# Projection of a sequence kernel: the memory's layers multiplied into the weights on the chip, values stored without their ones and spread by GpSimd

**Profile.** How to read it: one execution, slowest core, us unless ns; L and a number is a source line. 1 busy time by engine, 2 the same in 40 slices (tenths; PEclk the granted TensorE clock), 3 DMA queues, 4 the chain that set the end, 5 groups by cost and what they waited for, 6 DMA issues and landing times. The chain is left out here.

```text
span 2700.5 us, 41447 instructions
## 1 busy us (share of the span) xinstructions
PE 2508.2 (93%) x14606; PEld 1572.5 (58%) x14606; DVE 1738.1 (64%) x3522; ACT 1556.7 (58%) x2211; POOL 206.7 (8%) x302
## 2 busy tenths in 40 slices
PE   7999999999999999999999999998989999999998
PEld 4557864333333333333333333988878888888886
DVE  3556567888888888888888884777752434234342
ACT  3335524666766676676667678675654444344442
POOL 4221000000000000000000013000000000000000
PEclk9999987999999999999999999999999999999999
DMA  4558871110111110111111011211122000000000
GB/s 162 202 208 282 292 269 55 62 37 31 63 62 63 59 62 28 41 63 63 63 59 63 16 53 45 69 54 61 40 103 85 24 24 21 3 23 23 23 16 8
DMA packets 105007, 201.10 MB, mean 74 GB/s; under 512 B 10338, under 2 KB 56674, under 8 KB 96482
## 3 DMA queue, kind: packets, MB, share of 16 engines
q1 hardware_dynamic: 104868, 199.31, 21.0%
HBM read 114.84 MB, written 83.90 MB: 74 GB/s over the span
## 5 line engine op out<-in xcount | busy, mean ns | idle before, releaser
L1427 ACT ACTIVATE probs<-ps 128x1024 f32<-128x1024 f32 (+3 forms) x960 | 847.7, 936 | 336.4 <-PE ps L1074 336.1
L1768 DVE TENSOR_REDUCE cmax<-ps 128x1 f32<-128x512 f32 (+4 forms) x1408 | 726.9, 569 | 140.3 <-PE ps L1037 136.1
L1037 PE MATMUL ps<-k_stack,q_stack 64*128 64x512 f32 (+4 forms) x1920 | 616.8, 450 | 91.2 <-DVE cmax L1765 63.6
L1037 PEld LDWEIGHTS ps<-k_stack,q_stack 64*128 64x128 f32 x1920 | 283.9, 188 | 615.4 <-DVE cmax L1768 399.6
L1091 PE MATMUL ps<-probs,v_aug 128*32 128x512 f32 (+3 forms) x3840 | 472.2, 564 | 0.1
L1765 DVE CUSTOM_DVE_ANT_0 masked<-ps,mask_qk 128x512 bf16<-128x512 f32 x512 | 332.6, 687 | 70.0 <-PE ps L1037 68.5
L1074 PE MATMUL ps<-q_stack,k_stack 64*128 64x512 f32 (+2 forms) x1920 | 327.5, 393 | 14.4 <-ACT neg_row L1417 8.1
L1239 PE MATMUL ps<-a_hi,ffw_rest 128*128 128x512 f32 x640 | 252.0, 394 | 0.3 <-PEq L1266 0.3
L1593 ACT ACTIVATE full<-ps,cols 128x512 f32<-128x512 f32 x128 | 88.3, 690 | 281.5 <-PE ps L1239 281.5
L1239 PE MATMUL ps<-a_lo,ffw_rest 128*128 128x512 f32 x640 | 249.1, 389 | 0.0
L1074 PEld LDWEIGHTS ps<-q_stack,k_stack 64*128 64x128 f32 x1920 | 188.2, 186 | 80.6 <-ACT probs L1427 40.6
(11 more groups left out here) (224 smaller groups left out, 3108.7 us busy)
## 6 DMA issues: line engine op xcount, KB each, us to landing
k_stack<-k_hi SPq DMA_DIRECT2D x32, 544.0 KB
v_aug<-v_aug SPq DMA_DIRECT2D x16, 1088.0 KB
ffw_in<-ffw SPq DMA_DIRECT2D x8, 1408.0 KB, 8.8
ffw_hi<-ffw_hi_st SPq DMA_DIRECT2D x8, 1408.0 KB, 4.8
ffw_lo<-ffw_lo_st SPq DMA_DIRECT2D x8, 1408.0 KB, 5.7
k_stack<-k_lo SPq DMA_DIRECT2D x16, 544.0 KB
v_aug<-vx_st SPq DMA_DIRECT2D x32, 256.0 KB, 3.4
v_aug<-vm_st SPq DMA_DIRECT2D x32, 256.0 KB, 3.8
```

The lines of the kernel that those rows point to most:

```text
L1037: nc.tensor.matmul(chunk_ps[(ti, m)][:, 0:w], q_stack[par][rows, hl // 2, q0:q0 + P], k_stack[par][rows, hl // 2, first:first + w], start= ...
L1427: nc.scalar.activation(probs[:, n % NP_SLOTS, :, first:TILE], score_ps(b, pair)[:, :, first:TILE], ACT.Exp, scale=SCALE).then_inc(exp_done, 1)
L1768: nc.vector.tensor_reduce(dst, chunk, AX.X, ALU.max).then_inc(max_taken, 1)
```

**Starting point.**

| what | value |
|---|---|
| time, median of 3 runs (lowest to highest) | 2699.93 us (2698.06 to 2702.78) |
| the profiled execution's own time | 2702.51 us |
| span of the profile | 2700.5 us |
| busy share of the span: PE, DVE, ACT, POOL | 93%, 64%, 58%, 8% |
| bytes moved by the DMA engines | 201.10 MB, mean 74 GB/s |
| packets: all, under 2 KB | 105007, 56674 |

**Computes.**

```python
(pf, _), _ = jax.lax.scan(step, (params0, mom0), (Kc, Vc))
Q = qkv[..., :D]                                  # x @ Wq.T
mem_tok = silu(Q @ W1.T + b1) @ W2.T + b2         # with pf
tokens = concatenate([P, mem_tok, x], axis=1)     # 16 + 1024 + 1024 tokens
q, k, v = split(tokens @ Wqkv_attn.T)             # 16 heads of 16
attn = softmax(causal(q k.T / 4)); o = attn @ v
y = gelu((o @ Wo.T) @ ffW1.T + ffb1) @ ffW2.T + ffb2
out = y[:, 16 + 1024:]                            # then the memory again, and a gated feed-forward
```

**Change tried.** The memory's first layer is multiplied with Wq and its second layer with Wk and Wv once, on the chip, after the scan; b2 goes into a bias column for the keys and a row for the values. The groups q_mem and mt disappear, z is made from x, and km and vm are made from hm, whose contraction is 128 long instead of 256. The values are stored as 16 columns per head, with one DMA per tile for all groups of heads, loaded by each attention unit into v_in, and copied by GpSimd into the layout with ones, which are set once.

```diff
-PROJ = ["q_mem0", "q_mem1", "q0", "q1", "z", "kx0", "kx1", "mt0", "mt1", "vx0", "vx1",
-        "km0", "km1", "vm0", "vm1", None]
+PROJ = ["q0", "q1", "kx0", "kx1", "z", "vx0", "vx1", "km0", "km1", "vm0", "vm1"]
+PROJ += [None] * (-len(PROJ) % 8)
...
-    v_dram = dram("v_aug", [B, HEADS // GROUP, P, KEY_BLOCKS, GROUP * VW])
+    v_dram = dram("v_rows", [B, HEADS // GROUP, P, KEY_BLOCKS, GROUP * DH])
...
+        memp = [sb(f"memp_{p}", [P, KD * HID + 2 * D], F32R) for p in ("hi", "lo")]
+        b2_rows = sb("b2_rows", [P, KD, P])
+        k_bias = sb("k_bias", [P, KD])
+        v_bias = sb("v_bias", [P, 2, D])
...
-        vx_st = sb("vx_st", [P, TILE // P, HEADS, VW])
+        vx_st = sb("vx_st", [P, HEADS // GROUP, TILE // P, GROUP * DH])
...
+        v_in = sb("v_in", [P, KEY_BLOCKS, GROUP * DH])
...
-        N_PROJ = {"q": 2, "kx": 2, "vx": HEADS // GROUP, "km": 2, "vm": HEADS // GROUP}
+        N_PROJ = {"q": 2, "kx": 2, "vx": 1, "km": 2, "vm": 1}
...
+            def spread(u, par):
+
+                pool.wait_ge(v_loaded, 16 * (u + 1))
+                if u >= 2:
+                    pool.wait_ge(pv_done, BLOCKS_UNIT * (u - 1) + NP_SLOTS // 2)
+                nc.gpsimd.tensor_copy(v_aug[par][:, :, :].rearrange("p t (h c) -> p (t h) c", c=VW)[:, :, 0:DH],
+                                      v_in[:, :, :].rearrange("p t (h c) -> p (t h) c", c=DH)).then_inc(v_spread, 1)
...
-            for u in range(UNITS - 2):
-                clear(u)
-            clear(UNITS - 2)
+            spread(0, 0)
+            for u in range(UNITS - 1):
+                clear(u, [0])
+                spread(u + 1, 1 - u % 2)
+                clear(u, [1])
...
+            pe.wait_ge(params_ready, NC + 1)
+            for k in range(KD):
+                mm = nc.tensor.matmul(memkv_ps, w2_p[k], wa[:, k, D:3 * D], start=k == 0, stop=k == KD - 1)
+            mm.then_inc(memp_ready, 1)
+            pe.wait_ge(wq_loaded, 16)
+            for m in range(KD):
+                for k in range(KD):
+                    nc.tensor.matmul(memz_ps[:, m * HID:(m + 1) * HID], wq[:, k, m * P:(m + 1) * P], w1T_p[k], start=k == 0, stop=k == KD - 1)
+            for m in range(KD):
+                for k in range(KD):
+                    nc.tensor.matmul(k_bias_ps[:, m:m + 1], wa[:, k, D + m * P:D + (m + 1) * P], b2_p[k], start=k == 0, stop=k == KD - 1)
+            pe.wait_ge(b2_spread, KD)
+            for k in range(KD):
+                mm = nc.tensor.matmul(v_bias_ps, b2_rows[:, k, :], wa[:, k, 2 * D:3 * D], start=k == 0, stop=k == KD - 1)
+            mm.then_inc(memp_ready, 1)
+
...
-                                                 [(src[b][:, k, (2 * pair + j) * P:(2 * pair + j + 1) * P], wv_a(a, k, 0, D))
-                                                  for a, b in ((0, 0), (0, 1), (1, 0)) for k in range(KD)]) for j in range(2)])
+                                                 [(src[b][:, k, (2 * pair + j) * P:(2 * pair + j + 1) * P], w(a, k))
+                                                  for a, b in ((0, 0), (0, 1), (1, 0)) for k in range(n)]) for j in range(2)])
 
                 pe.wait_ge(w_lo_cut, 1)
-                by_feature("q_mem", wqm_b, x_p)
-                pe.wait_ge(w_lo_cut, 2)
                 by_feature("q", wq_a, x_p)
+                by_feature("kx", wk_a, x_p)
                 pe.wait_ge(memp_lo, 2)
-                after(i, plan, done, PROJ.index("q_mem1"))
-                by_feature("z", memp1_b, qm_p, outs=1)
-                by_feature("kx", wk_a, x_p)
+                pe.wait_ge(memp_hi, 5)
+                by_feature("z", memz_b, x_p, outs=1)
+                by_token("vx", x_p, lambda a, k: wv_a(a, k, 0, D))
                 after(i, plan, done, PROJ.index("z"))
-                by_feature("mt", memp2_b, hm_p, n=1)
-                by_token("vx", x_p)
-                after(i, plan, done, PROJ.index("mt1"))
-                by_feature("km", wk_a, mt_p)
-                by_token("vm", mt_p)
+                by_feature("km", memk_b, hm_p, n=1)
+                by_token("vm", hm_p, lambda a, k: memv_b(a), n=1)
...
+            def load_v(u):
+
+                if u:
+                    sp.wait_ge(v_spread, u)
+                sp.dma_start(v_in[:, :, :], v_units[bass.ds(u, 1)].rearrange("o p t n -> (o p) t n")).then_inc(v_loaded, 16)
...
-            def heads_of(tile, blocks, b, first):
-                for g in range(HEADS // GROUP):
-                    dst = v_dram[bass.ds(b, 1), g, :, first:first + blocks].rearrange("o p t n -> (o p) t n")
-                    src = tile[:, :, g * GROUP:(g + 1) * GROUP, :].rearrange("p t h c -> p t (h c)")
-                    yield dst, src
+            def heads_of(tile, b, first):
+                return (v_dram[bass.ds(b, 1), :, :, first:first + TILE // P].rearrange("o g p t n -> (o p) g (t n)"),
+                        tile[:, :, :, :].rearrange("p g t n -> p g (t n)"))
...
-                for dst, src in heads_of(vx_st, TILE // P, b, 1 + T // P + at // P):
-                    sp.dma_start(dst, src).then_inc(proj_stored["vx"], 16)
+                sp.dma_start(*heads_of(vx_st, b, 1 + T // P + at // P)).then_inc(proj_stored["vx"], 16)
...
-                hi("q_mem", qm_p[0])
-                act.wait_ge(slice_lo, SLICES + 1)
                 stored("q")
                 hi("q", q_st[0])
-                nc.scalar.activation(hm_full, psum("z"), ACT.Silu, bias=b1_p)
-                nc.scalar.activation(hm_p[0][:, 0, :], psum("z"), ACT.Silu, bias=b1_p).then_inc(proj_hi, 1)
+                act.wait_ge(slice_lo, SLICES + 1)
                 stored("kx")
                 hi("kx", kx_st[0])
-                for m in range(KD):
-                    nc.scalar.activation(mt_full[:, m, :], psum(f"mt{m}"), ACT.Identity, bias=b2_p[m])
-                    nc.scalar.activation(mt_p[0][:, m, :], psum(f"mt{m}"), ACT.Identity, bias=b2_p[m]).then_inc(proj_hi, 1)
+                nc.scalar.activation(hm_full[:, :], psum("z"), ACT.Silu, bias=b1_p)
+                nc.scalar.activation(hm_p[0][:, 0, :], psum("z"), ACT.Silu, bias=b1_p).then_inc(proj_hi, 1)
```

More of the change, by code:

```diff
@@ L240, with build @@
 assert TURN_FIRST < MAX_START
-def build(nc, xT, WqkvT, param0, PT, WaT, mix_w0, ffw0, cols0, x_tile, out_tile):
+def build(nc, xT, WqkvT, Wq, param0, PT, WaT, mix_w0, ffw0, cols0, x_tile, out_tile):
     ctx = ExitStack()
@@ L298, in build @@
         sb = sb_in(early)
-        wqkv = sb("wqkv", [P, KD, 3 * D])
+        wkv = sb("wkv", [P, KD, 2 * D])
+        wq = sb("wq", [P, KD, D])
         wa = sb("wa", [P, KD, 3 * D])
         pt = sb("pt", [P, KD, P])
-        w_hi = sb("w_hi", [P, KD, 4 * D], F32R)
+        w_hi = sb("w_hi", [P, KD, 3 * D], F32R)
         kp_st = [sb(f"kp_st_{p}", [P, KD, P], F32R) for p in ("hi", "lo")]
-        vp_st = sb("vp_st", [P, HEADS, VW])
+        vp_st = sb("vp_st", [P, HEADS, DH])
         scan = ExitStack()
@@ L328, in build @@
         x_t = sb("x_t", [P, KD, TILE])
[L329 to L333, removed]
+        w_lo = sb("w_lo", [P, KD, 3 * D], F32R)
+        hm_p = [sb(f"hm_{p}", [P, 1, TILE], F32R) for p in ("hi", "lo")]
+        hm_full = sb("hm_full", [P, TILE])
+        memp = [sb(f"memp_{p}", [P, KD * HID + 2 * D], F32R) for p in ("hi", "lo")]
+        b2_rows = sb("b2_rows", [P, KD, P])
+        k_bias = sb("k_bias", [P, KD])
+        v_bias = sb("v_bias", [P, 2, D])
         q_st = [sb(f"q_st_{p}", [P, KD, TILE], F32R) for p in ("hi", "lo")]
         kx_st = [sb(f"kx_st_{p}", [P, KD, TILE], F32R) for p in ("hi", "lo")]
-        vx_st = sb("vx_st", [P, TILE // P, HEADS, VW])
+        vx_st = sb("vx_st", [P, HEADS // GROUP, TILE // P, GROUP * DH])
         km_st = [sb(f"km_st_{p}", [P, KD, TILE], F32R) for p in ("hi", "lo")]
-        vm_st = sb("vm_st", [P, TILE // P, HEADS, VW])
+        vm_st = sb("vm_st", [P, HEADS // GROUP, TILE // P, GROUP * DH])
         x_p = [ffw[:, h * KD:(h + 1) * KD, :] for h in range(2)]
-        qm_p = [ffw[:, (2 + h) * KD:(3 + h) * KD, :] for h in range(2)]
         proj.close()
@@ L420, in w_block, with memz_b, memk_b, memv_b @@
             return block
-        wqm_b, wq_a, wk_a, wv_a = (w_block(n) for n in range(4))
-        def memp1_b(part, k, m):
+        wq_a, wk_a, wv_a = (w_block(n) for n in range(3))
+        def memz_b(part, k, m):
             return memp[part][:, k * HID:(k + 1) * HID]
-        def memp2_b(part, k, m):
+        def memk_b(part, k, m):
             return memp[part][:, KD * HID + m * P:KD * HID + (m + 1) * P]
+        def memv_b(part):
+            return memp[part][:, KD * HID + D:KD * HID + 2 * D]
         def split_terms(w, x, m, n, at):
@@ L455, in build @@
         kt_ps = [ps[:, n, :].rearrange("p (t n) -> p t n", n=D) for n in (1, 6)]
+        memz_ps, memkv_ps = ps[:, 6, 0:KD * HID], ps[:, 5, :]
+        v_bias_ps, k_bias_ps = ps[:, 6, KD * HID:KD * HID + D], ps[:, 7, 0:KD]
         sc_ps = [ps[:, 2 * n:2 * n + 2, :] for n in range(2)]
@@ L465, in score_ps @@
```

(115 more changed lines are left out.)

4 lines of the change are left out of this document (1 added, 3 removed).

**Outcome.** Change in run time: -1.5%.

| | before | after |
|---|---|---|
| time, median (lowest to highest) | 2699.53 us (2698.06 to 2702.78) | 2660.68 us (2657.80 to 2662.05) |
| ratio, with its 95% interval | | 0.9852 (0.984 to 0.9863) |
| span of the profile | 2700.5 us | 2658.4 us |
| busy: PE, DVE, ACT, POOL | 2508.2, 1738.1, 1556.7, 206.7 us | 2459.0, 1715.5, 1529.2, 222.5 us |
| bytes moved by DMA | 201.10 MB | 183.26 MB |

The account below looks back on a forecast made before the run. TensorE was taken to bound the projection before, and the stores after it. From 2699.9 us, 50 us came off for the stage and 2 us were added for products and copies: 2652 us, range 2639 to 2668 us.

Parts of the forecast that it names:

- TensorE bounds the projection: Projection, eight tiles: TensorE sets the 161.2 us before; matmuls per tile fall from 19.6 to 12.6 us, 101 us for eight.
- the stores end the waits first: Projection after the change: stores become the limit before TensorE; 39.5 MB take 118 us at 336 GB/s, put at 111 us.
- The stage gives 50 us: Whole projection stage: it takes 111 us, 50 us less than before.
- The products cost about 1 us net: Ahead of the first projection tile: on-chip weight products add about 4 us of TensorE work, mostly hidden, 1 us net.
- the wait for x: Ahead of the first projection tile: TensorE waited 5.74 us for x before the change, expected to hide most product work.
- GpSimd's copies are hidden, 1 us in all: Attention units: sixteen copies of about 1.7 us each fit GpSimd's 1,346 us of idle time; 1 us allowed for all.

**Why the prediction was nearly right, and where it missed.**

The main cause of the 38.9 us: TensorE set the length of the projection, and the change takes matmuls out of it. A tile's matmuls fell from 108 to 72, a tile from 19.7 us to 13.77 us, and the stage from 163.1 us to 118.5 us. The second half of the change is what lets TensorE have this. With the products alone and the values stored as before, the DMA engines were fully busy, a tile took 16.7 us, and the kernel 2683.5 us instead of 2660.7 us. The new storage alone, on the old matmuls, left a tile at 19.67 us and made the kernel 5.8 us slower (2705.4 us). Apart, the two halves gain 16.0 us and lose 5.8 us; together they gain 38.9 us. The loss is not the storage's own work: VectorE pauses for 0.35 us once in 128 instructions, in the kernel before just behind the start of a long instruction, where it costs nothing, and in that kernel, 24 times, just ahead of one that the attention waits for, 8.4 us in all.

1. *TensorE bounds the projection, and a tile's matmuls fall from 19.6 us to 12.6 us.* Right. With the wait between tiles removed, the tile took 12.6 us.

2. *Behind that, the stores end the waits first: 39.5 MB at 336 GB/s take 118 us, eased to 111 us.* This step failed in its mechanism. The steady tile of 13.77 us was 12.6 us of matmuls and about 1.2 us in which TensorE waited for VectorE to read km1 out of the bank that the next tile's q0 writes. With the banks laid out otherwise, tiles took 12.6 us and the kernel 2654.0 us. The rate itself was eased about rightly. Worked out alike, by bytes, time and share, the stage carried 355 GB/s (38.31 MB in 118.5 us at 91.1%), at which 39.5 MB take 111 us; the mixes with packets of 512 bytes in them carried 336 GB/s before, and 331 GB/s with the products and the old stores. But the engines had 9% of their time left, and in the seven steady tiles nothing waited for a store; with the bank's wait removed their share rose to 1.03 and more, which is full. The expected tile, 111 / 8 = 13.9 us, met the measured 13.77 us by accident.

3. *The stage gives 50 us.* It gave 44.6 us. The seven first tiles took 96.4 us, as an even share of 111 us would have it (97 us); the miss lies in the eighth, 22.1 us instead of 13.9 us (in the kernel before it was 23.0 us, against a steady 19.67 us). There the first attention unit's load stands ahead of the seventh tile's stores in the one issuing queue, and ScalarE waits 10.4 us for the store of q before it may write its staging tile again. TensorE stands idle for 4.7 us by it, and its last eighteen matmuls then run at half clock, 5.3 us instead of 2.9 us. With the load issued behind those stores the kernel took 2654.9 us. In the kernel before, the same wait was 4.3 us: the slower tile hid more of it.

4. *The products cost about 1 us net, as they fit into the wait for x.* This step failed in its overlap and its size. The products need the last update of the parameters, and only 2.47 us of the 5.74 us lay behind that update, so that no more than these could hide them. And they kept TensorE busy for 7.5 us, not 4 us, with a wait of 1.15 us for the copy of their result behind them: 8.69 us passed from the last update to the first tile. TensorE had been idle for 3.3 us ahead of them; its granted clock was 0.50 in their first 3.7 us and 0.66 in all, a mix of its levels of 1.2 and 2.4 GHz. Part of the price came back, as the first tile ran at full clock: 13.8 us, while without the products it took 15.6 us. Without them the kernel took 2656.4 us, 4.3 us less; the traces give a net price of 3.5 us, and of 2.3 us in three other kernels, in which TensorE was busy for 6.3 us of the same stretch, at a clock of 0.77, and the stretch took 7.5 us. The Trainium skill, "TensorE: Matmul & The Clock Gate", section "Wait — 56ns, not 53.3ns?", gives 426.7 ns from start to start for 512 columns with the array cold and 215.7 ns once warm. The trace agrees within some 8%: six such matmuls took 2.72 us from start to start at the projection's beginning in the kernel before (453 ns each) and 1.39 us one tile later (232 ns).

5. *GpSimd's copies are hidden, 1 us in all.* Right: 1.09 us each, and the attention and all behind it took 2324.0 us against 2323.7 us.

The sum was 2652 us, 8.7 us too low. In the profiles 5.4 us were too much expected of the stage and 5.2 us too little charged for the products. Working the other way, the last update ended 3.9 us earlier, and the 1 us for the copies was not needed; the other 3.0 us are that the profiled execution of before was so much above its median. The earlier update is not shown to be the change's: it ended between 207.3 and 211.2 us in the seven kernels profiled, the latest in that of before and the earliest in that of after. There two products of the first scan step took 2.84 and 3.66 us where they took 1.98 us each after.

**What to carry to other kernels.**

When a stage is bound by TensorE with DMA at an 88% share, work out the bytes per time at the new, shorter tile before taking matmuls away: here the smaller stores gave the stage 1.9 us alone, and the kernel 22.8 us once the matmuls were gone. Then look at the edges of the stage. The first and last tile have their own waits, and a load issued for the next stage ahead of the last stores is paid for when a staging tile has only one buffer. A bandwidth read from one mix of packet sizes is not the limit of another. And when an untouched stage changes its length, compare the starts of its instructions one by one before blaming the change: here a shift of the program by one VectorE instruction came with 8.2 us.

**What the runs showed of the hardware.**

The DMA engines of one core moved 383 GB/s over 20 us at a full share, four fifths of it in packets of 2 KB and the rest in packets of 1 KB, and 328 GB/s over 20 us at a full share where the values went in pieces of 512 bytes (the window below, of the kernel with the products alone). The Trainium skill, "DMA: Bandwidth & Descriptors", section "Specifications", puts the limit of HBM for one core at about 358 GB/s and that of the fabric at 435 GB/s. The 383 GB/s lies above the first, so here, with one core at work, the measurement decides; the second was not reached. By the traces a packet of 512 bytes took 28 ns on average, one of 1 KB 53 ns and one of 2 KB 87 to 91 ns, so small packets carry less in the same time.

```profile
255.00:275.00 20.00, 17.41 (x93) 15.11 (x93) 9.15 (x14) 11.31 (x15) 0.00 (x0) 0.91 1.03 328
```

VectorE paused for about 0.35 us once in every 128 of its instructions in the attention, in the kernel before and in that with the new storage alone, at the same count of instructions from the start. Where the pause fell beside a running instruction it cost nothing. With the new storage alone it fell ahead of a mask's instruction 24 times, and the attention and what follows took 8.2 us longer, though the mean durations of the maxima's, exponentials' and masks' instructions stayed within 1 ns of those before. What makes VectorE pause is not shown.
